# A pre-norm decoder layer: query and key matmuls moved across two stage borders, and separate slots for the last two output heads

### What is the reference?

```python
# x: (16, 56, 512), ctx: (16, 1500, 512), float32
x = x + attn(layernorm(x))              # 32 heads of 16, one K/V head, causal
n = layernorm(x)
h = concatenate([ctx, n], axis=1)       # 1556 keys per sequence
q = (n @ Wq).reshape(b, 56, 4, 8, 128)  # 32 heads of 128, 4 K/V heads
k, v = (h @ Wk), (h @ Wv)               # 4 heads of 128 each
x = x + softmax(q k^T / sqrt(128)) v @ Wo
n = layernorm(x)                        # router: 16 of 64 experts of rank 16
g = scatter(softmax(top_k(n @ Wr.T, 16)))
x = x + 2 * einsum('nkr,kdr->nd', (n A^T) * g, B)
```

### What does the change do?

Self attention computes the first half of the tokens of query heads 0 and 1 at its end, and the query projection only their second half. Three of cross attention's first eight key blocks are computed at the end of the query projection; cross attention's TensorE program waits for the identity after the remaining key blocks, not ahead of them. All stages share one PSUM tile, made at the start. The blank instructions at the start of TensorE's program go from 44 to 88. In the output stage heads 30 and 31 use slots 2 and 3, without a wait for TensorE.

```diff
+NK_EARLY = 3
...
-        m0 = m.ps("misc0", [P, BANK])
-        m1 = m.ps("misc1", [P, BANK])
-        sc = m.ps("scores", [P, 2, BANK])
-        tp = m.ps("transposed", [P, 2, BANK])
-        ob = m.ps("out", [P, 2, BANK])
+        sc, tp, m0, m1, ob = ps[:, 0:2], ps[:, 2:4], ps[:, 4], ps[:, 5], ps[:, 6:8]
...
-            blanks(pe, 44, m.sem("pe_blanks"))
+            def first_half(k):
+                pe.wait_ge(early.w_lo, k + 1)
+                pe.wait_ge(x2l_ok, NPAIR // 2)
+                cols = slice(0, NTOK // 2)
+                for c in range(DC):
+                    mm3(nc, ps[:, 2 * k, 0:NTOK // 2], (early.wh[:, k, c], early.wl[:, k, c]),
+                        (early.xh[:, c, cols], early.xl[:, c, cols]), start=(c == 0), stop=(c == DC - 1))
+
+            blanks(pe, 88, m.sem("pe_blanks"))
...
                 weighted(u, 1)
                 if u + 1 < NPAIR:
                     project_kv(u + 1)
+                if u == NPAIR - 1:
+                    pe.wait_ge(shift_ok, u * NS + 3)
+                    first_half(0)
                 turn(u, 3)
...
             turn_attn(NPAIR - 1)
             project_out(NPAIR - 1)
+            first_half(1)
             turn_xn2(NPAIR - 1)
... query projection
-            def head(i, k):
+            def head(i, k, halves=(0, 1)):
                 pe.wait_ge(w_lo, i * 2 + k + 1)
                 pe.wait_ge(q_lo, i * 2 + k + 1)
-                for h in range(2):
+                for h in halves:
...
+            def keys(n):
+                g, h = n // 2, n % 2
+                if n == 0:
+                    pe.wait_ge(next_w_lo, 1)
+                if h == 0:
+                    pe.wait_ge(next_c_lo, (g + 1) * DC)
+                pe.wait_ge(q_lo, H2 + 1)
+                a, cols = slice(h * HD2, (h + 1) * HD2), group_cols(g)
+                for c in range(DC):
+                    last = mm3(nc, border.ps[:, kv_bank(NJ - 1, n), 0:GW[g]], (split.w_hi[:, 0, c, a], split.w_lo[:, 0, c, a]),
+                               (split.c_hi[:, c, cols], split.c_lo[:, c, cols]), c == 0, c == DC - 1)
+                last.then_inc(border.kv_ps, 1)
+
-            with pe.Fori(0, LOOP) as i:
+            for k in range(2):
+                head(0, k, (1,))
+            with pe.Fori(1, LOOP) as i:
                 for k in range(2):
                     head(i, k)
...
+            for n in range(NK_EARLY):
+                keys(n)
... cross attention
-            pe.wait_ge(idn_in, 16)
-
...
-            for n in range(NK):
+            for n in range(NK_EARLY, NK):
...
                 keys((-1, 0), NJ - 1, n)
+            pe.wait_ge(idn_in, 16)
... output stage
+        def slot(i, k):
+            return k + 2 if isinstance(i, int) and i == NP - 1 else k
...
             def head(i, k):
+                z = slot(i, k)
                 act.wait_ge(w_in[k], i * 32 + 32)
-                act.wait_ge(head_ok, i * 2 + k + 1)
-                nc.scalar.activation(wh[k], wr[k], ACT.Copy).then_inc(w_hi, 1)
-                nc.scalar.activation(oh[k], orw[k], ACT.Copy).then_inc(w_hi, 1)
+                if z < 2:
+                    act.wait_ge(head_ok, i * 2 + k + 1)
+                nc.scalar.activation(wh[z], wr[k], ACT.Copy).then_inc(w_hi, 1)
+                nc.scalar.activation(oh[z], orw[k], ACT.Copy).then_inc(w_hi, 1)
```

More of the change, by code:

```diff
@@ L119, in __init__, with self_attention @@
         self.w_hi, self.w_lo = m.sem("w_hi"), m.sem("w_lo")
-def self_attention(nc, x, ident, mask, headmask, w_qkv, b_q, b_k, v_rows, v_bias, v_ones, w_o, b_o, x1, xn2T, w_q, early):
+def self_attention(nc, x, ident, mask, headmask, w_qkv, b_q, b_k, v_rows, v_bias, v_ones, w_o, b_o, x1, xn2T, w_q, early, ps):
     with ExitStack() as ctx:
@@ L567, in group_cols, with query_projection @@
     return slice(g * GROUP, g * GROUP + GW[g])
-def query_projection(nc, early, xn2T, w_q, q_dram, split, w_k, w_v, ctx_dram, vt_dram):
+def query_projection(nc, early, border, xn2T, w_q, q_dram, split, w_k, w_v, ctx_dram, vt_dram):
     with ExitStack() as ctx:
@@ L588, in query_projection @@
         late = m.sb("ctx_late", [P, 2, DC, GWMAX])
-        qb = m.ps("q", [P, 4, BANK])
-        tb = m.ps("v_tail", [P, 2, BANK])
+        qb, tb = border.ps[:, 0:4], border.ps[:, 6:8]
         w_in, w_hi, w_lo = early.w_in, early.w_hi, early.w_lo
@@ L778, in _, with __init__ @@
                     tail_values(n - 7)
+            for n in range(NK_EARLY):
+                keys(n)
 class Border:
-    def __init__(self, m, split):
-        self.ps = m.ps("ps", [P, 8, BANK])
+    def __init__(self, m, split, ps):
+        self.ps = ps
+        self.kv_ps = m.sem("kv_ps")
         raw = split.c_raw[:].rearrange("p r c w -> p r (c w)")
@@ L871, in cross_attention @@
         q_in = [m.sem(f"q_in{k}") for k in range(2)]
-        kv_ps, kv_hi, kv_lo = (m.sem(n) for n in ("kv_ps", "kv_hi", "kv_lo"))
+        kv_ps = border.kv_ps
+        kv_hi, kv_lo = m.sem("kv_hi"), m.sem("kv_lo")
         s_ps, s_out, max_ok = (m.sem(n) for n in ("scores_ps", "scores_out", "keymax"))
@@ L1550, in low_head @@
                 pool.wait_ge(w_hi, i * 4 + (2 * k + 1))
-                nc.gpsimd.tensor_tensor(wl[k], wr[k], wh[k].bitcast(F32), ALU.subtract).then_inc(w_lo, 1)
+                z = slot(i, k)
+                nc.gpsimd.tensor_tensor(wl[z], wr[k], wh[z].bitcast(F32), ALU.subtract).then_inc(w_lo, 1)
             with pool.Fori(FIRST + 1, LOOP) as i:
@@ L1625, in low_head @@
                 dve.wait_ge(w_hi, i * 4 + (2 * k + 2))
-                nc.vector.tensor_tensor(ol[k], orw[k], oh[k].bitcast(F32), ALU.subtract).then_inc(o_lo, 1)
+                z = slot(i, k)
+                nc.vector.tensor_tensor(ol[z], orw[k], oh[z].bitcast(F32), ALU.subtract).then_inc(o_lo, 1)
             with dve.Fori(FIRST + 1, LOOP) as i:
@@ L1752, in last_heads @@
                 for k in range(2):
-                    last = mm3(nc, ps[:, t], (oh[k][:, s], ol[k][:, s]), (wh[k], wl[k]), False, k == 1)
+                    z = slot(NP - 1, k)
+                    last = mm3(nc, ps[:, t], (oh[z][:, s], ol[z][:, s]), (wh[z], wl[z]), False, k == 1)
                 last.then_inc(acc_ok, 1)
@@ L1820, in build @@
     with ExitStack() as ctx:
+        ps = Space(nc, ctx, "all").ps("ps", [P, 8, BANK])
         split = Split(Space(nc, ctx, "split"))
+        border = Border(Space(nc, ctx, "border"), split, ps)
         with ExitStack() as first:
@@ L1825, in build @@
                            mats["v_rows"], mats["v_bias"], mats["v_ones"], mats["w_o"], mats["b_o"], mats["x1"], mats["xn2T"],
-                           mats["w_q"], early)
-            query_projection(nc, early, mats["xn2T"], mats["w_q"], mats["q"], split, mats["w_k"], mats["w_v"], mats["ctx"],
+                           mats["w_q"], early, ps)
+            query_projection(nc, early, border, mats["xn2T"], mats["w_q"], mats["q"], split, mats["w_k"], mats["w_v"], mats["ctx"],
                              mats["v_tail"])
-        border = Border(Space(nc, ctx, "border"), split)
         cross_attention(nc, split, border, mats["ident"], mats["ctx"], mats["xn2T"], mats["q"], mats["v_tail"], mats["oT"],
```

### What did one profiled run look like?

The page is one execution under the profiler, slowest core; times in us unless marked ns, Lnnn a source line. Parts: engine busy times, 40 slices in busy tenths (PEclk is TensorE's granted clock), DMA queues, the critical chain, the costliest instruction groups (busy, mean ns, idle before and its releaser), DMA issues. The chain is left out here.

```text
span 2863.5 us, 50171 instructions
## 1 busy us (share of the span) xinstructions
PE 2778.9 (97%) x16380; PEld 2552.3 (89%) x16380; DVE 2109.8 (74%) x2609; ACT 1683.6 (59%) x2581; POOL 1573.8 (55%) x1163
## 2 busy tenths in 40 slices
PE   8989989999999999999999999999999999998999
PEld 6769989999999999999999999999999999986877
DVE  4632358888888888888888888888888888884344
ACT  2323446666767676767676767676666666663321
POOL 1222325665757575757575757575757576654320
PEclk9989999999999999999999999999999999999999
DMA  2137621212222222222222222222213121224521
GB/s 79 49 124 260 225 75 31 68 32 69 49 51 52 51 52 58 50 50 50 50 50 50 50 50 52 51 51 52 63 37 80 31 69 31 47 60 131 202 73 48
DMA packets 296528, 200.38 MB, mean 70 GB/s; under 512 B 226828, under 2 KB 266348, under 8 KB 295292
## 3 DMA queue, kind: packets, MB, share of 16 engines
q1 hardware_dynamic: 281328, 161.94, 22.0%
q10 hardware_dynamic: 14172, 32.51, 3.1%
q0 software_dynamic: 816, 3.19, 0.3%
HBM read 143.48 MB, written 50.97 MB: 68 GB/s over the span
## 5 line engine op out<-in xcount | busy, mean ns | idle before, releaser
L1009 POOL TENSOR_TENSOR ca_keysum<-ca_keysum,ca_weights 128x448 f32<-128x448 f32 (+1 forms) x704 | 1084.1, 1540 | 60.0 <-POOL ca_keysum L1009 0.4
L1066 ACT ACTIVATE ca_weights<-border_ps 128x448 f32<-128x448 f32 (+1 forms) x832 | 449.1, 541 | 252.1 <-PE border_ps L88 229.0
L1209 DVE TENSOR_TENSOR ca_weights_lo<-ca_weights,ca_weights_hi 128x896 fp32r<-128x896 f32 x384 | 556.6, 1459 | 22.0 <-ACT ca_weights_hi L1084 21.1
L1177 DVE TENSOR_TENSOR ca_keymax<-border_ps,ca_keymax 128x448 f32<-128x448 f32 (+1 forms) x704 | 437.6, 622 | 90.0 <-ACT ca_weights L1066 68.2
L1188 DVE TENSOR_TENSOR ca_weights<-ca_weights,border_ps 128x1792 f32<-128x1792 f32 (+1 forms) x256 | 419.2, 1658 | 77.4 <-PE border_ps L1367 77.4
L1006 POOL TENSOR_TENSOR ca_keysum<-ca_weights 128x448 f32<-128x448 f32 x64 | 74.4, 1163 | 701.1 <-ACT ca_weights L1072 701.1
L86 PE MATMUL border_ps<-split_w_hi,split_ctx_hi 128*128 128x256 f32 x1536 | 440.9, 287 | 4.2 <-DVE ca_keymax L1177 1.9
L88 PE MATMUL border_ps<-split_w_hi,split_ctx_lo 128*128 128x256 f32 x1536 | 431.2, 281 | 0.0
L87 PE MATMUL border_ps<-split_w_lo,split_ctx_hi 128*128 128x256 f32 x1536 | 430.1, 280 | 0.0
L1084 ACT ACTIVATE ca_weights_hi<-ca_weights 128x896 fp32r<-128x896 f32 x384 | 364.1, 948 | 61.1 <-PE border_ps L88 27.3
L1072 ACT ACTIVATE ca_weights<-ca_weights 128x1792 f32<-128x1792 f32 (+1 forms) x256 | 355.2, 1414 | 74.3 <-DVE ca_weights L1188 74.2
(11 more groups left out here) (182 smaller groups left out, 5265.4 us busy)
## 6 DMA issues: line engine op xcount, KB each, us to landing
split_ctx_raw<-ctx SPq DMA_DIRECT2D x45, 768.0 KB, 5.0
q<-qp_q_stage_hi ACTq DMA_DIRECT2D x32, 448.0 KB, 2.5
q<-qp_q_stage_lo ACTq DMA_DIRECT2D x32, 448.0 KB, 2.7
ca_q_hi<-q SPq DMA_DIRECT2D x64, 224.0 KB, 3.2
ca_q_lo<-q SPq DMA_DIRECT2D x64, 224.0 KB, 3.5
ca_inv_wide<-inv SPq DMA_DIRECT2D x64, 224.0 KB, 3.9
oT<-ca_out_stage SPq DMA_DIRECT2D x64, 224.0 KB, 2.8
split_ctx_raw<-oT SPq DMA_DIRECT2D x32, 448.0 KB, 3.6
```

Source lines behind the costliest of these rows:

```text
L1009: nc.gpsimd.tensor_tensor(su[0:w], su[0:w], pr[0:w, c], ALU.add).then_inc(sum_ok, 1)
L1066: nc.scalar.activation(pr[0:w, c], bank[0:w, c % NBANK, 0:NQ], ACT.Copy).then_inc(s_out, 1)
L1177: nc.vector.tensor_tensor(mx[0:w], bank[0:w, c % NBANK, 0:NQ], pr[0:w, 0] if c == 1 else mx[0:w], ALU.max).then_inc(max_ok, 1)
L1209: nc.vector.tensor_tensor(ptl[:, s], pr[:, c:c + 2], pth[:, s].bitcast(F32), ALU.subtract).then_inc(lo_ok, 1)
```

### How long did it take before?

| | |
|---|---|
| median of three runs | 2875.17 us |
| profiled execution, its own time | 2865.27 us |
| its span | 2863.5 us |
| TensorE matmul busy | 2778.9 us (97%) |
| VectorE, ScalarE, GpSimd busy | 74%, 59%, 55% |
| first and last matmul of the query projection start | 195.4 us, 362.7 us |
| first matmul of cross attention starts | 371.02 us |
| output projection of self attention, pair 6 | 8 matmuls from 168.32 us, 3.67 us |
| the same, pair 7 (the last) | 8 matmuls from 181.33 us, 5.14 us |
| TensorE waits in the last pair of self attention | 2.40 us (for the last exponentials), 3.21 us (for the last normalized rows) |

### Did it help?

The kernel needs nearly the same time, 0.33% less.

The changed kernel takes 2863.23 us (median of 7 runs, 2858.86 to 2867.05), the kernel before 2875.17 us in the same comparison. The ratio is 0.9967, 95% interval [0.9957, 0.9977]: faster by about 9.5 us, between 6.6 and 12.4 us. One of the seven executions of the kernel before was slow (3905.92 us), and the ratio is of the others. The profiled execution after took 2862.26 us with a span of 2860.5 us.

A forecast was written before the change was run, and what follows sets the result against it. TensorE is busy 97% of the span, so gains come only where it idles or runs at half clock, at three stage borders. 2875.2 - 2.5 - 1.5 - 8 - 4.5 + 2.5 = 2861.2 us; 8 in 10 within 2852 to 2869 us.

The forecast's parts named there:

- Key blocks into the query projection's end: Query projection's end: three key blocks, about 6.2 us, fill TensorE's 8.0 us identity wait, no longer waited for; gain 8 us.
- Own slots for the last two output heads: Output projection's end: last two heads' conversions need no free slot; 3.2 us wait and slow matmuls go; gain 4.5 us.
- Half heads into self attention's end: Self attention's end: 24 matmuls moved into waits, worth 4.7 us of the query projection, partly lost to stores; gain 2.5 us.
- A warmer clock under the last output projection of self attention: Self attention's end: filled waits may keep the clock up under that projection, 5.14 us against 3.67 us before it; gain 1.5 us.
- Blank instructions: Start of TensorE's program: 44 blanks become 88 ahead of the first matmul, later loads hide part; cost 2.5 us.
- The strongest way to slower: Cross attention loop: moved code shifts instruction fetch, issue gaps of 20.4 us double, time 2881 us; chance of slower 0.04.

### Why the prediction's number came out, though three of its five terms were wrong

The measured gain, 9.5 us by the ratio (12 us between the medians), comes above all from the border between the query projection and cross attention. From the eviction of the last query head to the first copied score the kernel before takes 27.9 us and the changed one 19.2 us: 8.7 us. With the three key blocks alone put back this stretch takes 26.6 us, and two thirds of the gain are lost (ratio 0.9989 [0.9977, 1.0001]). The second source is the slots of the last two output heads, 3.8 us. The 44 more blank instructions take 6.7 us back.

The forecast was 2861 us, 8 times in 10 within 2852 to 2869 us, and the time is 2863.2 us. Three of its five terms were wrong, all in the same direction: two gains of 4.0 us in sum gave 0.7 us, and a cost of 2.5 us was 6.7 us. With the sizes measured the sum is 8.7 + 3.8 + 0.7 - 6.7 = 6.5 us where 14 us were forecast, and the time would be 2868.7 us, just inside the range. That the number lies within 2 us is luck.

- **Key blocks into the query projection's end, forecast 8 us: right.** 8.7 us, of which 7.4 us are the blocks and 1.3 us the wait for the identity, which now stands behind the key blocks. TensorE idles 1.27 us at the border instead of 7.96 us and keeps its high clock.
- **Own slots for the last two output heads, forecast 4.5 us: right, somewhat small.** The 3.2 us wait falls to 0.7 us, and from the copy of head 29's weights to the router's first matmul the time goes from 25.3 us to 21.5 us: 3.8 us. With the slots alone put back this stretch took 26.6 us and the ratio was 0.9987 [0.9977, 0.9996].
- **Half heads into self attention's end, forecast 2.5 us: wrong.** The forecast took the 24 matmuls as 4.7 us of the query projection (52 in 10 us make it 4.6) and let the stores cost about half. The runs show no gain inside the query projection. A head's eviction, ScalarE's copy of its queries out of PSUM, waits for the store of the head two before it, and the conversion of a later head's weights waits for the eviction. Before the change the fifth head's low part was done at 217.60 us and its first matmul started at 217.65 us, so this chain had no slack to give. From the first matmul of the query projection to the fifth eviction it is 27.9 us before, 28.0 us after (27.5 to 29.7 us in four traces), and 28.6 us with the half heads put back in the changed kernel. With the 5 MB of bulk loads spread over the stage instead, no eviction waits for a store and the fifth comes 18.1 us after the first instead of 23.5 us. The loads were the limit: the store of the first head's low part, issued at 205.64 us, let the third head go only at 217.4 us while three queues moved 10.2 MB in 28 us. The Trainium skill, "DMA: Bandwidth & Descriptors", under "Queues, rings and completion order", says that a DMA engine takes turns between the queues that have work, a packet at a time. The late store fits that, but the turns themselves are not seen here. What the moved matmuls gave is at the end of self attention: from the store of the residual rows of pair 6 to the query projection's first matmul it is 22.6 us before (172.74 to 195.36) and 21.9 us after (176.94 to 198.89), 0.7 us. With the half heads put back it took 24.1 us in one trace, so it may be up to 2.1 us; the whole kernel showed no loss then (ratio 0.9959 [0.9942, 0.9975] against 0.9967 [0.9957, 0.9977]).
- **A warmer clock under the last output projection of self attention, forecast 1.5 us: wrong.** It took 5.38 us with the gap ahead of it filled, 5.14 us without. TensorE still waits 1.25 us and 0.63 us just before it. The granted clock of 180 to 185 us went from 0.57 to 1.00, but that of 185 to 190 us, under the projection, is 0.66: the low clock came later and for a shorter time, but under the projection.
- **Blank instructions, charged 2.5 us: the term was mis-sized.** The first matmul moved by 6.7 us, 0.153 us a blank, and the assumption that later loads hide part of it was wrong: from the first matmul to the next group, which waited for a load before the change, it is 2.2 us before and 2.1 us after, so they hid 0.1 us. With 44 blanks in the changed kernel the ratio went to 0.9937 [0.9918, 0.9956] and the first matmul back to 7.68 us. In the trace after the change only 4.2 us of it is left at the end of self attention, because that trace also had its first scores at high clock (0.98 us for two matmuls, 1.80 us in the first trace of the kernel before). Between traces of like clock it is all there: a second trace of the kernel before had the scores at high clock too, and against that one the query projection starts 6.0 us later (192.89 and 198.89 us), although the moved half heads shorten the way there by 0.7 us; of the changed kernel's variants with the scores at low clock, two with 88 blanks start it at 201.5 us and the one with 44 at 194.36 us.
- **The strongest way to slower, doubled waits for instructions in cross attention: didn't come.** They are 20.4 us in 47 pieces before and 20.5 us in 44 after.

The sum of 6.5 us lies just under the measured interval (6.6 to 12.4 us). What the ratio has beyond it, 3 us, lies within what cross attention scatters by from one execution to the next (2217 to 2231 us in the traces); no part of the change was shown to cause it. The ratios of whole kernels agree with these sizes only roughly: 6.3 us for the key blocks, 5.7 us for the slots and 8.6 us for the blanks, each a difference of two ratios and uncertain by 4 to 6 us. The spans of the two traces, 2863.5 and 2860.5 us, differ by 3.0 us alone, as the profiled execution before was 10 us faster than the median.

### What carries over to other kernels?

Work moved across a barrier pays where the engine that ends last there is idle for reasons of its own, as three key blocks did for 7.4 us. It pays little ahead of a chain that is already just in time, here 0.7 us for 24 matmuls of 4.6 us: before moving matmuls forward, look at what releases the fifth or sixth unit of the stage, not the first. Filler instructions at the head of an engine's program are on the path, here 0.153 us each, and a burst of loads at a stage's start should wait when the stage's own stores are what lets its buffers go.

### What did the runs show of the hardware?

TensorE's wait for instructions inside the loop of cross attention has two forms. One comes to 0.25 us nearly every time. The other, at one place of the loop, is anything from nothing to 2.3 us in the same trace. One of the long waits in the changed kernel (start, us, instruction, idle before):

```profile
659.18 0.44 PE L87 MATMUL all_ps<-ca_q_hi,ca_k_hi 128*128 128x448 f32 x1 [2.30 <-issue]
```

The granted clock and the busy time around such a wait (start and end in us, then length, busy time of TensorE, weight loads, VectorE, ScalarE, GpSimd, granted clock, DMA share, GB/s):

```profile
654.00:656.00 2.00, 2.00 (x13) 1.97 (x12) 0.71 (x2) 2.00 (x3) 1.92 (x2) 1.00 0.83 161
656.00:658.00 2.00, 0.89 (x5) 0.48 (x3) 1.44 (x2) 2.00 (x5) 1.84 (x3) 1.00 0.62 137
658.00:660.00 2.00, 0.82 (x4) 0.80 (x5) 2.00 (x4) 1.10 (x2) 1.92 (x2) 1.00 0.01 4
660.00:662.00 2.00, 2.00 (x8) 1.77 (x7) 2.00 (x2) 0.54 (x1) 1.92 (x2) 0.51 0.03 8
662.00:664.00 2.00, 2.00 (x8) 1.80 (x7) 1.15 (x2) 1.25 (x2) 1.92 (x2) 0.63 0.00 0
664.00:666.00 2.00, 2.00 (x12) 1.83 (x11) 1.72 (x2) 1.38 (x4) 1.92 (x2) 1.00 0.00 0
```

The wait ends at 659.18 us, after a stretch of busy DMA engines, and the clock then goes from 1.00 to 0.51, that is from 2.4 to 1.2 GHz. A sequence that holds one takes 141.0 us, its neighbour 138.0 us, the shortest 137.1 us. The changed kernel's trace has three such waits of 2.3 us, the first of the kernel before two, the second one. The Trainium skill, "Runtime: NRT & Kernel Launch", under "Instruction fetch mechanics", says that a taken branch to code outside the pages held has to fetch it by DMA before it can go on. That would fit a wait that comes with other DMA traffic, but no run here tells that cause from others.

Matmuls of 448 columns at high clock start 0.203 us apart in some executions and 0.207 us in others, constant through the later heads of the query projection, with the same code. At low clock they start 0.37 us apart (195.87, 196.24, 196.61 us in the kernel before). The Trainium skill, "TensorE: Matmul & The Clock Gate", under "Back-to-back issue gap", gives the isolated gap of N columns as N/2.4 + 2.5 ns when warm and N/1.2 ns when cold, from which an estimate for 448 columns is 0.189 and 0.373 us. The cold estimate agrees with these rows, the warm one is below both spacings seen.

Self attention is not steady either: in kernels with the 88 blanks the same instructions from 25.4 us on ended in a first residual store at 54.81, 57.47 or 61.24 us. In the slowest of these traces the clock read 0.50 between 43 and 48 us:

```profile
38.00:43.00 5.00, 5.00 (x36) 5.00 (x35) 1.59 (x4) 0.54 (x1) 0.00 (x0) 0.65 0.00 0
43.00:48.00 5.00, 4.52 (x15) 3.34 (x15) 0.53 (x2) 0.00 (x0) 0.00 (x0) 0.50 0.01 3
48.00:53.00 5.00, 5.00 (x34) 4.33 (x32) 3.44 (x10) 0.58 (x1) 0.97 (x3) 0.83 0.00 0
```

A change worth a few microseconds here can't be read from the spans of two traces. It can be read from the distance between two events of one stage, better in several traces than in one pair.
